# Four consecutive tokens on a partition, and column strides of four on TensorE

## The diff under test

A block's token number p * 4 + t, no longer t * 128 + p, is now that of tile t on partition p. So a partition's share of a block is one run of 2 KB in DRAM, in the loads of x and y and in the store of the output, instead of four runs of 512 B. To keep time along the columns in order, the transposes of tile t write every fourth column of PSUM from t on, and the stationary loads read every fourth column of an SBUF tile. The ids by which rows are scattered to y_dram follow. The number of instructions and the bytes are as before.

```diff
--- before.py
+++ after.py
@@ -102,10 +102,10 @@
 
     h_dram = nc.dram_tensor("h_dram", [NEXP * REG + (NTILE - 2 * NTOK // P) * P, ROW], F32).ap()
     y_dram = nc.dram_tensor("y_dram", [2 * NTOK + pads.shape[0] * P, P], F32).ap()
-    y_tiles = y_dram[0:2 * NTOK].rearrange("(n p) d -> p n d", p=P)
-
-    x_tiles = x.rearrange("b (k t p) d -> (b k) p t d", t=NT, p=P)
-    out_tiles = out.rearrange("b (k t p) d -> p (b k t) d", t=NT, p=P)
+    y_tiles = y_dram[0:2 * NTOK].rearrange("(n p t) d -> p n t d", p=P, t=NT)
+
+    x_tiles = x.rearrange("b (k p t) d -> (b k) p t d", t=NT, p=P)
+    out_tiles = out.rearrange("b (k p t) d -> (b k) p t d", t=NT, p=P)
 
     with ExitStack() as ctx:
         def sb(name, shape, dt=F32):
@@ -368,6 +368,10 @@
             if 0 <= b < NB:
                 f(b, *a)
 
+        def own(t):
+
+            return slice(t, TB, NT)
+
         def half(v):
 
             return v % 2
@@ -465,10 +469,10 @@
             for b in range(NB):
                 for k in range(2):
                     sp.dma_start(y_in[k][:, b, :].rearrange("p (t n) -> p t n", n=P),
-                                 y_tiles[:, (k * NB + b) * NT:(k * NB + b + 1) * NT, :]).then_inc(s_yin[b], 16)
+                                 y_tiles[:, k * NB + b, :, :]).then_inc(s_yin[b], 16)
             for b in range(NB):
                 sp.wait_ge(s_out3, b + 1)
-                sp.dma_start(out_tiles[:, b * NT:(b + 1) * NT, :],
+                sp.dma_start(out_tiles[b],
                              res[:, b, :].rearrange("p (t n) -> p t n", n=P)).then_inc(s_store, 16)
             sp.wait_ge(s_store, 16 * NB)
 
@@ -505,7 +509,7 @@
                 wait(pe, s_xn1, b + 1)
                 wait(pe, s_khat, b)
                 for t in range(NT):
-                    ins = pe.transpose(abank[:, t * P:(t + 1) * P], xn1[:, t, :], ident[:, :])
+                    ins = pe.transpose(abank[:, own(t)], xn1[:, t, :], ident[:, :])
                 ins.then_inc(s_t1, 1)
 
             def project(b, n):
@@ -526,7 +530,7 @@
                 wait(pe, s_tgt, TGT_STEPS * (b - 3))
                 wait(pe, s_var2, b - 2)
                 for t in range(NT):
-                    ins = pe.matmul(x_sq[:, t * H:(t + 1) * H], ksq[:, t * P:(t + 1) * P], head_ones[:, :],
+                    ins = pe.matmul(x_sq[:, t * H:(t + 1) * H], ksq[:, own(t)], head_ones[:, :],
                                     start=True, stop=True)
                 ins.then_inc(s_n2, 1)
 
@@ -534,7 +538,7 @@
                 wait(pe, s_rnw, b + 1)
                 wait(pe, s_act, 5 * b + 5 if b else 1)
                 for t in range(NT):
-                    ins = pe.transpose(abank[:, t * P:(t + 1) * P],
+                    ins = pe.transpose(abank[:, own(t)],
                                        rn_wide[:, t, :, :].rearrange("p h k -> p (h k)"), ident[:, :])
                 ins.then_inc(s_rnT, 1)
 
@@ -567,7 +571,7 @@
                 if b == 0:
                     pe.wait_ge(s_woc, 2)
                 for t in range(NT):
-                    ins = pe.matmul(bank[:, t * P:(t + 1) * P], og[:, t * P:(t + 1) * P], wo_c[:, b // BPB, :],
+                    ins = pe.matmul(bank[:, t * P:(t + 1) * P], og[:, own(t)], wo_c[:, b // BPB, :],
                                     start=True, stop=True)
                 ins.then_inc(s_out, 1)
 
@@ -582,10 +586,10 @@
                     wait(pe, s_tgt, TGT_STEPS * (b - 1))
                     wait(pe, s_rt, RT_STEPS * routed)
                 for t in range(NT):
-                    pe.matmul(mean[:, t:t + 1], og[:, t * P:(t + 1) * P], mean_col[:, :], start=True, stop=True)
+                    pe.matmul(mean[:, t:t + 1], og[:, own(t)], mean_col[:, :], start=True, stop=True)
                 wait(pe, s_sq, b + 1)
                 for t in range(NT):
-                    ins = pe.matmul(sq[:, NT * H + t:NT * H + t + 1], oc_sq[:, t * P:(t + 1) * P], mean_col[:, :],
+                    ins = pe.matmul(sq[:, NT * H + t:NT * H + t + 1], oc_sq[:, own(t)], mean_col[:, :],
                                     start=True, stop=True)
                 ins.then_inc(s_var, 1)
 
@@ -1724,7 +1728,7 @@
     import numpy as np
 
     tile = np.arange(NTOK // P)
-    ids = np.arange(P)[:, None, None] + tile[None, None, :] * P + np.array([0, NTOK])[None, :, None]
+    ids = np.arange(P)[:, None, None] * NT + (tile // NT * TB + tile % NT)[None, None, :] + np.array([0, NTOK])[None, :, None]
     full = 2 * NTOK // P
     ntile = -(-(full + NEXP - 1) // U) * U
     pads = np.zeros((NEXP + ntile - full, P, P + 1), np.float32)
```

## The computation

```
h = layernorm(x) * (1 + ca) + sa
q, k, v = silu(h Wq'), silu(h Wk'), silu(h Wv');  f = log_sigmoid(h Wf');  k /= |k|
S_t = exp(f_t) S_{t-1} + k_t v_t' ;  o_t = q_t S_t            # a scan over the tokens
o = layernorm(o * sigmoid(h Wg1' Wg2')) * ln_w ;  x = x + ga * (o Wo')
h = layernorm(x) * (1 + cb) + sb
x = x + gb * (shared experts(h) + the best 2 of 8 experts(h), weighted by softmax)
```

## Baseline

| what | value |
|---|---|
| time, median of 3 runs | 495.77 us (494.93 to 497.38) |
| the profiled execution | 497.74 us, its span 495.9 us |
| mean granted clock of TensorE, whole span | 0.916 of full speed |
| PE, matmuls | 395.5 us busy, 80% of the span |
| PEld, stationary loads, which overlap PE | 307.6 us, 62% |
| DVE | 362.6 us, 73% |
| POOL | 292.7 us, 59% |
| ACT | 200.3 us, 40% |
| DMA packets | 32965, of which under 512 B 4362, under 2 KB 29970 |

### Its profile

How to read it: one execution, slowest core, us unless ns; L and a number is a source line. 1 busy time by engine, 2 the same in 40 slices (tenths; PEclk the granted TensorE clock), 3 DMA queues, 4 the chain that set the end, 5 groups by cost and what they waited for, 6 DMA issues and landing times. The chain is left out here.

```text
span 495.9 us, 8690 instructions
## 1 busy us (share of the span) xinstructions
PE 395.5 (80%) x2116; PEld 307.6 (62%) x2117; DVE 362.6 (73%) x1029; ACT 200.3 (40%) x502; POOL 292.7 (59%) x338
## 2 busy tenths in 40 slices
PE   2875756879889999999999988787898988998000
PEld 2552444557677786877857667576787877877000
DVE  4779698888889899898999974552665655665194
ACT  4445213234435255354332341422554544554250
POOL 2147472524967848568477665371776867778262
PEclk9998887978999999999899996989999999999555
DMA  9800000000000100000001010032322323231682
GB/s 258 358 1 0 1 1 0 2 0 1 12 28 6 34 11 7 33 7 27 13 11 33 6 44 27 18 85 51 90 78 81 91 74 85 80 86 49 191 243 85
DMA packets 32965, 28.57 MB, mean 58 GB/s; under 512 B 4362, under 2 KB 29970, under 8 KB 32658
## 3 DMA queue, kind: packets, MB, share of 16 engines
q1 hardware_dynamic: 28578, 19.20, 13.7%
q0 software_dynamic: 4352, 8.95, 5.5%
HBM read 17.10 MB, written 12.10 MB: 59 GB/s over the span
## 5 line engine op out<-in xcount | busy, mean ns | idle before, releaser
L1128 POOL TENSOR_TENSOR qS<-S,qT 128x512 f32<-128x512 f32 x56 | 71.5, 1278 | 42.5 <-PE obank L559 32.3
L1242 POOL DMA_INDIRECT y_dram<-S x72 | 70.8, 984 | 15.6 <-POOL carrier L1241 9.0
L1660 DVE COPY qS<-ff 128x256 f32<-128x256 f32 x72 | 30.6, 424 | 46.0 <-PE ff L815 45.9
L559 PE MATMUL obank<-qS,gather_v 128*128 128x512 f32 x112 | 62.0, 646 | 2.6 <-POOL qS L1128 2.4
L1145 POOL DMA_INDIRECT h_dram<-h,target_i x56 | 55.8, 997 | 13.5 <-issue 12.1
L546 PE MATMUL at<-vT_hi,spread_v 128*128 128x512 f32 x64 | 42.4, 662 | 14.0 <-DVE S L1379 13.5
L1366 DVE TENSOR_TENSOR at<-at,khat 128x512 f32<-128x512 f32 x64 | 43.4, 688 | 9.1 <-PE at L547 8.7
L1076 ACT ACTIVATE S<-ff 128x256 f32<-128x256 f32 x72 | 27.6, 383 | 40.4 <-PE ff L808 40.4
L806 PE MATMUL ff<-w_hi,vT_lo 128*128 x72 | 34.7, 483 | 8.6 <-DVE vT_lo L1646 8.6
L1379 DVE TENSOR_TENSOR_SCAN S<-decay,S,at 128x512 f32<-128x512 f32 x32 | 40.4, 1268 | 0.1
L1379 DVE TENSOR_TENSOR_SCAN S<-decay,at 128x512 f32<-128x512 f32 x32 | 38.5, 1208 | 0.2
(11 more groups left out here) (254 smaller groups left out, 1045.2 us busy)
## 6 DMA issues: line engine op xcount, KB each, us to landing
S<-h_dram SPq DMA_DIRECT2D x72, 64.5 KB, 1.8
work<-in_w13T SPq DMA_DIRECT2D x1, 2560.0 KB, 9.3
xall<-in_x SPq DMA_DIRECT2D x8, 256.0 KB, 5.5
w_hi<-y_dram SPq DMA_DIRECT2D x8, 256.0 KB, 4.7
w_lo<-y_dram SPq DMA_DIRECT2D x8, 256.0 KB, 5.2
out<-work SPq DMA_DIRECT2D x8, 256.0 KB, 2.2
w_sb<-in_w2T SPq DMA_DIRECT2D x1, 1280.0 KB, 12.0
y_dram<-S POOLq DMA_INDIRECT x72, 2.3
```

Source lines behind the costliest of these rows:

```text
L559: pe.matmul(obank[:, :], gather_v[:, v, :], product, start=(v == 0), stop=(v == HD - 1)).then_inc(s_red, 1)
L1128: pool.tensor_tensor(qS[:, v % 2, :], S[:, v, :], qT[:, b % 2, :], ALU.mult).then_inc(s_qS, 1)
L1242: pool.indirect_dma_start(out=y_dram[:, :], out_offset=bass.IndirectOffsetOnAxis(ap=rows[:, u, P:P + 1].bitcast(I32), axis=0), in_=y_sb[:, ...
L1660: dve.tensor_copy(t_GT[:, u % RING, :], ff[2 + u % 2][:, 0:HID]).then_inc(s_tGT, 1)
```

## A guess before measuring

It took a nearly full PE to bound the block stage, and y loads, then DVE's unbroken chain, the end. Savings of 3 + 0.4 + 0.4, about 4 us, with nothing added for strides, gave 491.9 us, range 488.5 to 498.0.

## Measured

Change in run time: +6.8%.

The kernel is slower. It took 530.81 us in the median of 10 runs (529.1 to 533.64), the kernel before 497.44 us in 10 (492.4 to 499.48): ratio 1.0683, 95% interval 1.0647 to 1.0719.

The account below looks back on a forecast made before the run.

Parts of the forecast that it names:

- These slow four-byte passes hide a stride, so that nothing is added there: Block stage, stationary loads and transposing matmuls: taken as likeliest that 16-byte strides add no time.
- The room: Block stage: slack to hide a stride, from 209 ns per contiguous load of 128 columns, 1.6 ns a column.
- The transposes: Block stage: their PSUM writes at 16-byte stride were to add nothing, at 318 ns a matmul, 2.5 ns a column.
- a slower PE would show: Block stage: PE is busy 76.55 of 80 us and DVE 71.88, so added PE time would be visible.
- The rival: Block stage: stride not hidden, loads half as long again, half on the path, 13 us more; slower: 0.17.
- The gain at the end: Kernel end: first y pair about 1 us earlier, third block about 3 us, last store some 0.4 us sooner.
- The front: Kernel start: DVE starts on the first x load at 3.72 us; longer packets were given 0.4 us.
- forecast saving of about 4 us: Whole kernel: 3 us for the third y block, 0.4 for the last store, 0.4 at the start.
- The routed tiles: Routed tiles: the row scatter keeps its packets, so they should not move.

## Looking back

### Why the prediction was wrong

The main cause of the slowdown, 530.81 us and not 497.44, is the stationary loads that read every fourth column of an SBUF tile, a stride of 16 bytes. A load with its narrow matmul takes 0.227 us and not 0.109, 3.77 us more for the 32 of a block, and the granted clock of TensorE falls to half for mostly some 7 us from the end of these loads on. With the strided loads put alone into the kernel before it took 532.03 us (ratio 1.0726); with contiguous loads put back alone into the changed kernel it took 494.98 (0.9981).

Point by point:

- **"These slow four-byte passes hide a stride, so that nothing is added there" failed.** This is the step that turned the prediction round: it put the cost of the strided loads at nothing, and they cost 29.8 us of PE time and, through the clock, some 7 to 10 more. The room was read from a mean of 209 ns a load, 1.6 ns a column. That mean is not a rate: loads overlap. Eight contiguous loads of one group and their matmuls follow the group before them in 0.89 us, 0.11 us a load or 0.87 ns a column. The strided ones take 1.8 ns. The room taken for granted, nearly a factor of two, was overlap. The start times in the timeline of the kernel before already hold it.
- **The transposes were judged rightly.** The same sentence put the cost of their strided writes at nothing. Writing PSUM with a stride of 16 bytes left their matmul at 314 ns against 318, and the changed kernel with contiguous loads, which keeps those writes, lost nothing.
- **That a slower PE would show, since between 120 and 200 us it is busy 76.55 of 80 us, held.** PE's added time came through almost whole: 40.1 us more busy, 6.9 us less idle, 33.2 us of span. Issuing the same matmuls twice with contiguous loads, so added TensorE work without any stride, cost 46 us (the kernel took 542.11).
- **The rival, a loss that ends near 505 us, had the right place and too small a size.** It took the strided load as half as long again and half of that on the path, 13 us. The load's time from start to start doubled, and nearly all of it (29.8 us) lay on the path. The rival also had no term for the clock: PE's other instructions took 10.3 us longer than in the kernel before, and 7.1 longer than in the changed kernel with contiguous loads. With the stride in only two of the four groups the clock fell too, and the kernel took 517.47 us.
- **The gain at the end was 1.2 us and not 3.4.** The forecast let the third block of y, which starts DVE's unbroken work, come 3 us sooner, and the last store 0.4. The longer packets brought the first pair of y to ACT 0.7 us sooner and the start of DVE's unbroken chain 1.3 us sooner, 8.58 us behind the first issue and not 9.91. The second pair still landed 2.13 us behind the first (2.78 before), and ACT's 1.3 us and DVE's own work on it stand ahead of the third block. The last store gained nothing: 6.1 us from the last addition to the end, as before.
- **The front gained 0.27 us at its first DVE instruction** and 0.13 us at the first scan (23.31 us against 23.44), where 0.4 was given. So the forecast saving of about 4 us was not there even without the loss: with contiguous loads put back the changed kernel had a ratio of 0.9981, and 4 us less would be 0.992, below its interval (0.9944 to 1.0017).
- **The routed tiles did not move, as said:** 122.8 us before and 123.1 after, from the first tile to the first y load.

Two pages bear on this. The Trainium skill, "SBUF — State Buffer", section "Door 1: The DMA port swizzle", has a note that SBUF is read in lines of 16 bytes, and that two hits per line are needed for full bandwidth. The runs agree: at 8 bytes of stride (two hits) a load took 213 ns, at 16 bytes (one hit) 329. It also lets fp32 stride for free up to 4; if that means every fourth column, these loads differ, and the measurement decides. The same note says that any non-contiguous access to PSUM significantly slows matmuls. For these fp32 transposes the trace differs, 314 ns against 318, and so does the time of the kernel that keeps these writes (0.9981); the measurement decides.

The clock's fall is shown, in the windows behind the loads. Its price is a difference in PE's busy time, 7 to 10 us, and not measured by itself. What exactly makes the clock fall is open: it fell at the end of all six stretches of some 7.3 us with strided loads, at the end of or right behind all six of some 5.4 us in which half the loads were strided, and also with 8.2 us of contiguous ones; behind some 3.7 us at the 8-byte stride it fell in three of six, and behind the kernel before's some 3.5 us of contiguous ones in one of six (at 234.9 us). That the regular falls follow from the strided loads, or from the longer stretch that they make, was shown; which of the two counts was not separated.

### What to carry to other kernels

Before a layout makes TensorE read a stationary operand with a stride, count bytes: 4-byte columns every 8 bytes were nearly free here, every 16 bytes doubled each load (no other stride was run), while strided PSUM writes of the transposes cost nothing that showed. Longer DMA packets are worth only what the transfers hold on the path, here 1.2 us at the end and 0.1 to 0.3 at the start. Take an engine's true rate from the start times of back-to-back instructions, not from the mean duration of overlapping ones, and on a full TensorE add the price of a clock that may fall behind a longer stretch of narrow matmuls, here 7 to 10 us of PE time.

### What the runs showed of the hardware

- A strided load (16 bytes) did not slow at the lower clock: a group of 8 took 2.01 us at a granted clock of 1.00 and 2.00 where it was 0.50. Contiguous ones did: a group of 16 took 1.93 us at 1.00, and 3.08 in a window where it was 0.66. The strided load is thus not bound by TensorE's clock; that the reads of SBUF bound it is an inference.
- The granted clock fell to 0.50 while PE was listed as busy all through the windows around the fall. The Trainium skill, "TensorE: Matmul & The Clock Gate", section "What's actually happening", says that activity releases the throttle. Here the clock fell although PE was listed as busy all through the windows ahead, with narrow matmuls that follow at the pace of their loads; read as listed busy time, that activity does not account for these falls.
- With packets of 2 KB and not 512 B the queue's own issues were shorter too: 0.43 us for a y load and not 0.51, and 3.29 us and not 5.96 for the last six loads of x.
